# Expert slots that add to a table of sums in DRAM and finish their own rows

### What does this kernel compute?

```python
def _L1_ffn_ref(x, w1, b1, w2, b2, down_w, down_b, up_w, gamma, beta):
    ...
    sparse = sparse / (jnp.sum(sparse, axis=-1, keepdims=True) + EPS)
    z = _gelu(jnp.einsum('bsh,ehd->bsed', x, down_w) + down_b)
    expert_out = jnp.einsum('bsed,edh->bseh', z, up_w)
    moe_out = jnp.einsum('bseh,bse->bsh', expert_out, sparse)
    return _layer_norm(x + moe_out, gamma, beta)
...
x = x + _L1_ffn_ref(_layernorm(x, axis=-1)[None], ...)[0]
```

### Which lines change?

The DRAM buffer of slot rows is gone. Two tables in DRAM take its place, both with one row for each token: one of sums, which starts as the normalised stream and has two more columns for the two gates, and one of residual plus beta. A slot gathers its rows of both tables, adds its gated rows to the sums, and scatters them back with the next gate in front. It also takes the layer norm of the sums and scatters the result to the output. A token's second expert thus overwrites what its first expert's slot wrote. Empty rows of a slot have an index out of bounds, and their writes are dropped. GpSimd starts a slot's gathers only when both scatters of the slot before have landed. The tokens' order in the tables follows the output's layout. The final stage of tiles and the filling of unused slots are gone.

```diff
@@ sync engine
+                sp.wait_ge(S["stream_ready"], 1)
+                sp.dma_start(sum_dram.rearrange("(p t) d -> p t d", t=TT)[:, :, 0:D], t0).then_inc(S["sum_made"], 16)
+                sp.wait_ge(S["base_ready"], 1)
+                sp.dma_start(base_dram.rearrange("(p t) d -> p t d", t=TT), xt).then_inc(S["base_made"], 16)
...
                 expert_weights(1, [(w_down[1], A["down"][1]), (w_up[1], A["up"][1])])
                 sp.wait_ge(S["route_ready"], 1)
...
-                with sp.Fori(1, empty + 1) as k:
-                    sp.dma_start(y_dram[bass.ds(SLOTS * P - k * P, P), :], stream_dram[0:P, :]).then_inc(S["y_filled"], 16)
+                sp.wait_ge(S["gates_ready"], 1)
+                sp.dma_start(sum_dram.rearrange("(p t) d -> p t d", t=TT)[:, :, D:D + 2], two_gates).then_inc(S["sum_made"], 16)
...
-                with sp.Fori(0, TT) as t:
-                    sp.wait_ge(S["out_tile"], t + 1)
-                    sp.dma_start(out[:, bass.ds(t, 1), :], xt[:, bass.ds(t, 1), :]).then_inc(S["out_stored"], 16)
-                sp.wait_ge(S["out_stored"], 16 * TT)
@@ scalar engine, in the slot loop
+                            act.wait_ge(S["slot_var"], s)
+                            act.sem_inc(Tally.passed[act.engine], 1)
+                            nc.scalar.activation(z_root, z_var, ACT.Sqrt).then_inc(S["slot_root"], 1)
@@ vector engine, ahead of the gates' logits
+                dve.wait_ge(S["rows_in"], 64)
+                for t in range(TT):
+                    V.tensor_tensor(xt[:, t, :], xt[:, t, :], hs[1][0:TL, 0:D], ALU.add)
@@ vector engine, in the slot loop
-                    dve.wait_ge(S["y_free"], s)
+                    dve.wait_ge(S["sum_in"], s * 16)
+                    dve.wait_ge(S["slot_free"], s)
+                    V.tensor_copy(z_rows[:, D:D + 2], sum_rows[:, D + 1:D + 2].to_broadcast([P, 2]))
                     for c in range(2):
+                        half = slice(c * (D // 2), (c + 1) * (D // 2))
                         dve.wait_ge(S[f"up_done{c}"], s + c)
-                        o = V.tensor_copy(y_rows[:, c * (D // 2):(c + 1) * (D // 2)], jp[1][:, c, 0:D // 2])
-                    o.then_inc(S["y_ready"], 1)
+                        link(V.scalar_tensor_tensor(z_rows[:, half], jp[1][:, c, 0:D // 2], sum_rows[:, D:D + 1],
+                                                    sum_rows[:, half], ALU.mult, ALU.add))
+                        if c == 1:
+                            dve.sem_inc(S["y_ready"], 1)
+                            dve.sem_inc(S["sum_ready"], 1)
+                        b = V.bn_stats(z_stat[:, 6 * c:6 * c + 6], z_rows[:, half])
+                    link(b)
+                    dve.sem_inc(Tally.passed[dve.engine], 1)
+                    link(V.bn_aggr(z_mv, z_stat))
+                    V.tensor_scalar(z_var, z_mv[:, 1:2], LN_EPS, None, ALU.add).then_inc(S["slot_var"], 1)
+                    V.scalar_tensor_tensor(t_rows, z_rows[:, 0:D], z_mv[:, 0:1], hs[0][:, 0:D], ALU.subtract, ALU.mult)
+                    dve.wait_ge(S["slot_root"], s)
+                    link(V.reciprocal(z_var, z_root))
+                    dve.wait_ge(S["base_in"], s * 16)
+                    V.scalar_tensor_tensor(o_rows, t_rows, z_var, base_rows, ALU.mult, ALU.add).then_inc(S["out_ready"], 1)
@@ GpSimd
-                pool.dma_start(stream_dram.rearrange("(t p) d -> p t d", p=TL), t0).then_inc(S["stream_saved"], 16)
+                pool.dma_start(stream_dram.rearrange("(p t) d -> p t d", t=TT), t0).then_inc(S["stream_saved"], 16)
...
+                pool.wait_ge(S["sum_made"], 32)
+                pool.wait_ge(S["base_made"], 16)
+                pool.sem_inc(S["slot_free"], 1)
                 with pool.Fori(1, end) as s:
+                    nc.gpsimd.tensor_copy(own, members[:, bass.ds(s + -1, 1)]).then_inc(S["own_member"], 1)
+                    pool.wait_ge(S["own_member"], s)
+                    pool.sem_inc(Tally.passed[pool.engine], 1)
+                    nc.gpsimd.indirect_dma_start(sum_rows, None, sum_dram, bass.IndirectOffsetOnAxis(ap=own, axis=0)).then_inc(
+                        S["sum_in"], 16)
+                    nc.gpsimd.indirect_dma_start(base_rows, None, base_dram, bass.IndirectOffsetOnAxis(ap=own, axis=0)).then_inc(
+                        S["base_in"], 16)
                     pool.wait_ge(S["x_turned"], s + 1)
                     gather(s + 1, s + 2)
-                    pool.wait_ge(S["y_ready"], s + 1)
-                    pool.dma_start(y_dram[bass.ds(s * P - P, P), :], y_rows).then_inc(S["y_saved"], 16)
-                    pool.wait_ge(S["y_saved"], s * 16)
-                    pool.sem_inc(S["y_free"], 1)
+                    nc.gpsimd.tensor_copy(saved_to, keepers[:, bass.ds(s + -1, 1)]).then_inc(S["save_member"], 1)
+                    pool.wait_ge(S["save_member"], s)
+                    pool.wait_ge(S["sum_ready"], s)
+                    pool.sem_inc(Tally.passed[pool.engine], 1)
+                    nc.gpsimd.indirect_dma_start(sum_dram, bass.IndirectOffsetOnAxis(ap=saved_to, axis=0), z_rows, None,
+                                                 bounds_check=N - 1, oob_is_err=False).then_inc(S["sum_saved"], 16)
+                    pool.wait_ge(S["out_ready"], s)
+                    pool.sem_inc(Tally.passed[pool.engine], 1)
+                    nc.gpsimd.indirect_dma_start(out_dram, bass.IndirectOffsetOnAxis(ap=saved_to, axis=0), o_rows, None,
+                                                 bounds_check=N - 1, oob_is_err=False).then_inc(S["out_saved"], 16)
+                    pool.wait_ge(S["sum_saved"], s * 16)
+                    pool.wait_ge(S["out_saved"], s * 16)
+                    pool.sem_inc(S["slot_free"], 1)
-                for i in range(CHOICES * TT):
-                    k = i % 2 * TT + i // 2
-                    nc.gpsimd.indirect_dma_start(y_got[k], None, y_dram, bass.IndirectOffsetOnAxis(ap=places[:, k:k + 1], axis=0)).then_inc(
-                        S[f"y_gathered{i // 4}"], 16)
```

More of the change, by code:

```diff
@@ L251, in build @@
                  "stream_ready", "stream_saved", "expert_w0", "expert_w1", "x_gathered", "x_turned", "member_ready",
-                 "xt_ready", "down_done0", "down_done1", "z_ready0", "z_ready1", "slots_ready", "up_done0", "up_done1", "y_ready", "y_saved", "y_free", "y_filled", "y_gathered0", "y_gathered1", "y_gathered2", "y_gathered3",
-                 "y_gathered4", "rows_in", "shift_ready", "normal_ready", "out_tile", "out_stored"]
+                 "xt_ready", "down_done0", "down_done1", "z_ready0", "z_ready1", "slots_ready", "up_done0", "up_done1", "y_ready", "rows_in", "sum_made", "base_made", "base_ready", "gates_ready", "own_member", "save_member", "sum_in", "base_in", "sum_ready",
+                 "sum_saved", "slot_free", "slot_step", "slot_var", "slot_root", "out_ready", "out_saved", "out_stored"]
         S = {n: ctx.enter_context(nc.semaphore(n)) for n in names}
@@ L354, in build @@
         stream_dram = nc.dram_tensor("stream_dram", [N, D], F32, kind="Internal").ap()
-        y_dram = nc.dram_tensor("y_dram", [SLOTS * P, D], F32, kind="Internal").ap()
+        sum_dram = nc.dram_tensor("sum_dram", [N, D + 2], F32, kind="Internal").ap()
+        base_dram = nc.dram_tensor("base_dram", [N, D], F32, kind="Internal").ap()
         w_down = [R[:, 0:KE * D], F0[:, 0:KE * D]]
@@ L362, in build @@
         z_feat = wsl[0][:, 0:KE * P]
-        y_rows = ys[0][:, 0:D]
+        sum_rows, base_rows = X[:, 0:D + 2], X[:, 1024:1024 + D]
+        z_rows, t_rows, o_rows = TC[:, 0:D + 2], TC[:, 1024:1024 + D], TC[:, 2048:2048 + D]
+        z_stat = TC[:, 3072:3072 + 12]
+        z_mv, z_var, z_root = TC[:, 3088:3090], TC[:, 3092:3093], TC[:, 3094:3095]
         before = hs[0][0:TL, D:D + 2 * TL]
         token_no = hs[1][0:TL, D:D + TT]
-        places = hs[1][0:TL, D + 16:D + 16 + CHOICES * TT].bitcast(I32)
+        row_no, first_no = hs[1][0:TL, D + 16:D + 16 + TT], hs[1][0:TL, D + 28:D + 29]
         first_slot = hs[1][0:1, D + 40:D + 40 + EXPERTS + 2].bitcast(I32)
         members = hs[1][:, D + 64:D + 64 + SLOTS + 2].bitcast(I32)
-        member = hs[1][:, D + 100:D + 101].bitcast(I32)
+        member, own, saved_to = [hs[1][:, D + 100 + k:D + 101 + k].bitcast(I32) for k in range(3)]
+        keepers = hs[1][:, D + 320:D + 320 + SLOTS + 2].bitcast(I32)
+        drop, real = hs[1][:, D + 352:D + 352 + SLOTS + 2], hs[1][:, D + 384:D + 384 + SLOTS + 2]
+        two_gates = kst[0:TL, 800:800 + 2 * TT].rearrange("p (t c) -> p t c", t=TT)
+        early, late, part_a, part_b = [kst[0:TL, 820 + k * TT:820 + (k + 1) * TT] for k in range(4)]
         hot_row = [f[0:TL, KE * D:KE * D + TT * P // 2].bitcast(F16).rearrange("p (t c) -> p t c", t=TT) for f in (F0, F1)]
         hot_slot = ys[1][0:TL, 0:CHOICES * TT * (SLOTS + 2) // 2].bitcast(F16).rearrange("p (i s) -> p i s", i=CHOICES * TT)
```

(82 more changed lines are left out.)

### What does the profiler show before the change?

One profiled execution on the slowest core, in us unless ns is written; L12 is line 12 of the kernel. 1 busy time (PEld: TensorE's weight loads), 2 busy tenths in 40 slices (PEclk: granted clock), 3 DMA queues, 4 the chain that ended last, 5 costly groups with the idle time before them and its releaser, 6 DMA issues.

```text
span 2865.7 us, 35632 instructions
## 1 busy us (share of the span) xinstructions
PE 2579.6 (90%) x13712; PEld 1670.6 (58%) x13712; DVE 1070.6 (37%) x2231; ACT 538.6 (19%) x1036; POOL 384.4 (13%) x290
## 2 busy tenths in 40 slices
PE   5777998999999999999999989999999599999970
PEld 5566754555554444444555559559654578878850
DVE  7788214000165665653421358009421400010007
ACT  0111102111003333332310023113201111111111
POOL 0000000000006666674000000000000000000012
PEclk9898999999999999999999999999999799999995
DMA  2000202121000000103011120000004531033234
GB/s 78 1 1 12 55 1 65 37 61 33 6 0 1 1 1 1 34 1 82 1 33 39 66 61 26 9 0 17 12 0 160 197 150 39 33 126 128 119 144 139
DMA packets 54626, 141.03 MB, mean 49 GB/s; under 512 B 14504, under 2 KB 40611, under 8 KB 51647
## 3 DMA queue, kind: packets, MB, share of 16 engines
q1 hardware_dynamic: 43056, 88.68, 8.9%
q0 software_dynamic: 11456, 50.77, 6.0%
HBM read 115.32 MB, written 25.66 MB: 49 GB/s over the span
## 4 chain that ended last, share of the span: by engine, by line
PE 81%; DVE 7%; issue 4%; DVEq 3%; DMA 1%; ACT 1%; POOL 1%; SPq 0%; POOLq 0%; ACTq 0%
PE job_banks L599 20%; PE job_banks L667 14%; PE job_banks L1126 9%; PE job_banks L1138 9%; PE job_banks L1066 5%; PE job_banks L913 5%; PE job_banks L947 5%; PE unit_bank L964 4%; PE job_banks L838 2%; DVE hstage L1591 1%; PE job_banks L783 1%; PE job_banks L951 1%; DVE R L1727 1%; PE unit_bank L742 1%; PE job_banks L825 1%
## 5 line engine op out<-in xcount | busy, mean ns | idle before, releaser
L599 PE MATMUL job_banks<-F,weights 128*128 128x417 f32 (+1 forms) x1056 | 379.4, 522 | 9.3 <-DVE F L1666 5.0
L599 PEld LDWEIGHTS job_banks<-F,weights 128*128 128x128 f32 x1056 | 203.0, 193 | 183.7 <-issue 180.7
L1727 DVE TENSOR_REDUCE R<-job_banks 125x1 f32<-125x417 f32 x360 | 194.2, 586 | 146.4 <-PE job_banks L913 145.8
L783 PE MATMUL job_banks<-hstage 125*128 125x100 bf16 x2160 | 152.8, 232 | 60.5 <-DVE hstage L1591 55.3
L913 PE MATMUL job_banks<-R,F 64*125 64x417 f32 x720 | 168.2, 546 | 23.3 <-DVE R L1760 11.0
L783 PEld LDWEIGHTS job_banks<-hstage 125*128 125x128 bf16 x2160 | 124.2, 112 | 84.7 <-DVE hstage L1591 84.2
L599 PE MATMUL job_banks<-R,F 125*128 125x417 f32 (+1 forms) x444 | 158.6, 512 | 1.8 <-ACT F L1162 1.2
L947 PE MATMUL job_banks<-F,R 64*125 64x417 f32 x720 | 157.5, 514 | 1.7 <-DVE R L1727 1.7
L1126 PEld LDWEIGHTS job_banks<-kstage,R 128*128 128x128 f32 x1344 | 154.8, 195 | 5.0 <-DVE kstage L2006 1.5
L1126 PE MATMUL job_banks<-kstage,R 128*128 128x128 f32 x1344 | 155.0, 278 | 1.1 <-DVE kstage L2006 1.1
L1066 PE MATMUL job_banks<-weights,F 128*125 128x192 f32 x800 | 146.3, 331 | 6.8 <-DMA TC<-in_gat_w 3.9
(11 more groups left out here) (360 smaller groups left out, 3471.5 us busy)
## 6 DMA issues: line engine op xcount, KB each, us to landing
R<-in_down SPq DMA_DIRECT2D x4, 3072.0 KB, 12.0
R<-in_up SPq DMA_DIRECT2D x4, 3072.0 KB, 19.1
F<-in_down SPq DMA_DIRECT2D x4, 3072.0 KB, 11.3
F<-in_up SPq DMA_DIRECT2D x4, 3072.0 KB, 18.8
y_dram<-ystage POOLq DMA_DIRECT2D x24, 384.0 KB, 2.7
weights<-in_wqkv SPq DMA_DIRECT2D x12, 384.0 KB, 3.0
R<-in_gat_wt POOLq DMA_DIRECT2D x1, 4608.0 KB, 14.8
X<-in_x SPq DMA_DIRECT2D x1, 3750.0 KB
```

Source lines behind the costliest of these rows:

```text
L599: mm = nc.tensor.matmul(jp[s][0:m, c, 0:n], lhs(s, k), rhs(k, at, n), start=(k == 0), stop=(k == kts - 1))
L783: mm = nc.tensor.matmul(sets[b % 2][:, k, 0:4 * PER], hot_src[s][:, k * TL:k * TL + P], hot_dst[s].rearrange("p q d -> p (q d)"), start=Fa ...
L1727: V.tensor_reduce(peaks[:, t, h, c:c + 1], banks[0:TL, bank + h, 0:CW], AX.X, ALU.max).then_inc(S["turn_used"], 1)
```

### How fast was the old version?

| what | value |
|---|---|
| time, median of 3 runs | 2866.52 us (2865.97 to 2869.19) |
| profiled execution, its own time | 2867.46 us |
| its span in the profile | 2865.7 us |
| TensorE busy | 2579.6 us, 90% |
| VectorE busy | 1070.6 us, 37% |
| ScalarE busy | 538.6 us, 19% |
| GpSimd busy | 384.4 us, 13% |
| data moved by DMA, whole span | 141.03 MB, 49 GB/s |

### What did the forecast say?

The prediction took TensorE to set the pace of the expert stage, at 21.7 us a slot. From 2866.5 us it took 63 us saved at the end and added 7 us for front and stalls: 2810.5 us, range 2799 to 2832.

### What happened to the run time?

Change in run time: -2.2%.

The changed kernel takes 2803.76 us (median of 4 runs, 2802.27 to 2805.7) against 2866.24 us for the kernel before in the same series: a ratio of 0.9781, 95% interval 0.9764 to 0.9798, or 62.5 us less. The profiled execution took 2804.4 us, its span is 2802.6 us (before: 2865.7 us).

A forecast was written before the change was run, and what follows sets the result against it.

The forecast's parts named there:

- The end: Behind the last slot: the store, twenty gathers and tile work go, about 11 us replaces them, so 63 us are saved.
- the old end: Behind the last up product in the kernel before: 71.5 us to the last vector operation, output store done near 74.5 us.
- The new end: Behind the last slot: vector work about 5 us, one scatter issue 1.2 us, its landing about 5 us; 11 us in all.
- The loop: Inside the slots: the scatter and gather round trip fits in 21.7 us, with few TensorE stalls, 1 us in sum.
- The front: Before the first slot: two more table stores and queued gate pairs make the first gathers or first release 6 us late.
- the first release: At the front: it or the first gathers were expected to come late by 6 us.
- The gate pairs: At the front: they queue behind the second expert's weights, part of the reason for the 6 us of lateness.

### Why was the prediction right, and where two of its terms were wrong?

The predicted time, 2810 us with a range of 2799 to 2832 us, held the measured 2803.76 us, and the direction was right. The main cause of the outcome is that the final stage behind the last slot is gone: the stretch from the last up product to the end fell from 87.7 to 10.0 us, and the kernel before with that stage left out took 2788.4 us, 79.4 us less than with it. The front of the expert stage costs 14.3 us. That the sum came within 7 us is in part luck: two terms were too small, by 14.7 us of saving and by 8.3 us of cost, and offset each other.

**The end: 63 us forecast, 77.7 us in the traces.** The step that failed is the size of the old end. I took the last output store to be done 3 us behind the last vector operation, so that the old end would be 74.5 us. The span ends 16.2 us behind that operation, and the old end is 87.7 us. The ten stores of 375 KB left at about 130 GB/s with the DMA engines 0.31 busy, some 2.9 us each, while VectorE made a tile every 1.86 us; they were the path, not the vector work. With the same stores cut into partitions 0 to 111 and 112 to 124, the kernel before took 2854.9 us, 12.9 us less. A row for this lay open: the stream store of the same 125 partitions took 43.0 us for 3.84 MB, which is 89 GB/s, beside other loads. The new end was forecast at 11 us and is 10.0 us, partly by luck: the last scatter landed 2.5 us after its issue and not 5 us, and 1.8 us that I had not counted follow it.

**The loop: 1 us of stalls forecast, 0.3 us in the traces.** The forecast was that the round trip of scatter, wait and gather, 18 us, fits into the 21.7 us of a slot, and that a stretch beside weight loads is hidden too, as TensorE needs the result only at its next up products. From a slot's last product to the use of the sums in the next, 14 us pass in most slots and up to 22.5 us beside weight loads; VectorE and GpSimd wait for DMA in it, TensorE does not. With two more gathers in every slot, 23 of 24 slots kept their time, the second grew by 5.6 us, and the kernel took 2811.5 us.

**The front: 6 us forecast, 14.3 us in the traces.** I had expected the first gathers or the first release to come late. The late first gather cost 6.6 us: it shared the DMA engines with the table stores and the second expert's weights. With all three table stores cut in the same way the gather landed in 4.1 us, and the changed kernel took 2792.9 us, some 11 us less than with them whole. The gate pairs did come late, at 2284.7 us, but TensorE never waited for them. What the sum lacked was the third weight tile of the gate network: it landed 18.3 us after issue instead of 7.0, and TensorE waited 5.8 us and then ran its next products at a granted clock of 0.52 of full speed, close to the lower level of 1.2 GHz, where before the clock was 1.00. The sum had no term for the new token order, and that order is the cause of the late tile: the kernel before with the order alone took 2876.1 us, 8.4 us more, with the tile landing after 22.0 us. With the two table stores alone the tile landed after 7.1 us. Counted from the issue of the stream store, the first down product came 9.3 us later than before with the order alone, 4.0 us later with the table stores alone, and 16.0 us later in the changed kernel, of which 2 us are the pause named below. So the two parts together account for nearly all of it.

Why does a store delay a load on another queue? In all four traces with the new order the tile landed within 0.4 us of the end of the stream store; before, it landed 25 us ahead of it. With contiguous rows the stream store went out in fewer packets and faster: the software queue moved 5.04 MB in 443 packets in the changed kernel from 2160 to 2260 us and 5.54 MB in 2416 packets before, a mean of 11.4 against 2.3 KB. The Trainium skill, "DMA: Bandwidth & Descriptors", section "Queues, rings and completion order", says that each DMA engine takes turns between its queues packet by packet. That a queue with larger packets then gets a larger share is my inference; the counts and landings here agree with it. In the run with the token order alone the DMA engines also moved 203 to 289 GB/s in the stretch where the old store was nearly alone at 130 GB/s, so the new store seems to use more of the engines as well. Which of the two weighs more was not separated.

**What stays open.** TensorE's one-hot products started 2.0 us behind the vector operation that they needed, with no wait shown, and only in the changed kernel's own trace, not in its two variants; up to 2 us of the front may be due to that. The changed kernel's time was compared with its variants across two series, and the fronts are read from one trace each, whose starts differ by up to 3 us. The 5.7 us in which nothing is seen at the end of the kernel without the final stage are not explained.

### What carries over to other kernels?

Work that stands alone behind the last product can be worth its full length, and in the shadow of a loop bound by TensorE it can cost nothing: here 4 row transfers a slot and a round trip of 14 to 22.5 us, product to sums, hid behind slots of 21.7 us. Price a final store by its rate and by the partitions it spans, not by the landing of one transfer: stores of 125 partitions drained at about 130 GB/s, and cut into 112 and 13 they kept up with VectorE at 191. When stores are added or their layout is changed, look for the small loads and gathers that TensorE waits for in the same stretch; their landing, not the bytes, is the price.

### What did the runs show of the hardware that was not expected?

- A faster store made the kernel slower: with the stream store down from 43.0 to 30.5 us, a load of 384 KB on another queue went from 7.0 to 22.0 us and landed just as the store did, and the kernel took 8.4 us more.
- A row gather that lands in 4 to 5 us took 11 to 12 us beside stores that kept a third of the DMA time and a weight load, and 4.1 us once the stores were spread and done.
- After a wait of 5.8 us TensorE's granted clock was 0.52 over the next 5.4 us, and after one of 3.9 us 0.58 over 2.5 us.
